# Gate, residual and row sum in one VectorE instruction, row variance on ScalarE, in the expert stage of a fused ViT block

## The diff under test

The gate and the residual go into one VectorE instruction a tile, which reads the expert's product straight from PSUM and also sums its rows. A small multiplication makes minus the mean of it. ScalarE no longer scales by the gate; it squares the centred rows with a sum for each row, and folds the division by 256 into the square root. The row statistics (`bn_stats`, `bn_aggr`) go, and so does the buffer `c_py`. VectorE and ScalarE take some pairs one step earlier than before, and `keep` comes one step earlier.

```diff
--- before.py
+++ after.py
@@ -1442,9 +1442,9 @@
             below = sb("c_below", [P, 2, 2], F32, pc)
             gk = sb("gk", [P, 4, 2], F32, pc)
             idx = sb("c_idx", [P, DEPTH, 2], I32, pc)
-            py = sb("c_py", [P, 2, 2, D], F32, pc)
+            dump = sb("c_dump", [P, 2, D], F32, pc)
             z = sb("c_z", [P, 2, 2, D], F32, pc)
-            st, mv = sb("c_st", [P, 2, 2, 6], F32, pc), sb("c_mv", [P, 2, 2, 2], F32, pc)
+            zs, nm, sq = (sb(n, [P, 2, 2], F32, pc) for n in ("c_zs", "c_nm", "c_sq"))
             ve, rs = (sb(n, [P, 2, 2], F32, pc) for n in ("c_ve", "c_rs"))
             zg = sb("c_zg", [P, 2, 2, D], F32, pc)
             res = sb("res", [P, DEPTH, 2, D], F32, pc)
@@ -1457,8 +1457,8 @@
             kmax_ready, thr_ready = (sem("c_" + s) for s in ("kmax", "threshold"))
             loaded = [sem(f"c_loaded{i}") for i in range(DEPTH)]
             sent = [sem(f"c_sent{i}") for i in range(DEPTH)]
-            (yt_ps, yt_out, mm_ps, below_s, gk_s, py_s, z_s, st_s, mv_s, ve_s, rs_s, zg_s, res_s, idx_s) = (
-                sem("c_" + s) for s in ("yT_ps", "yT", "expert_ps", "below", "gk", "py", "z", "st", "mv", "ve", "rs",  "zg", "res", "index"))
+            (yt_ps, yt_out, mm_ps, below_s, gk_s, z_s, nm_s, sq_s, ve_s, rs_s, zg_s, res_s, idx_s) = (
+                sem("c_" + s) for s in ("yT_ps", "yT", "expert_ps", "below", "gk", "z", "nm", "sq", "ve", "rs",  "zg", "res", "index"))
             blk = pc.enter_context(nc.Block(no_gpsimd_drain=True))
 
             @blk.sync
@@ -1491,23 +1491,22 @@
                     wait(act, mm_ps, k.n() - 1)
                     nc.scalar.activation(yt[:, p], ps_t[p][:], ACT.Copy).then_inc(yt_out, 1)
 
-                def weighted(k):
+                def squares(k):
                     p = k.slot(2)
-                    wait(act, mm_ps, k.n() + 1)
-                    wait(act, gk_s, k.turn(2) + 1)
-                    wait(act, z_s, k.n() - 1)
+                    wait(act, nm_s, k.n() + 1)
+                    wait(act, ve_s, k.n() - 1)
                     for i in range(2):
-                        nc.scalar.activation(py[:, p, i, :], ps_y[p][:, i, :], ACT.Copy,
-                                             scale=gk[:, k.slot(4), i:i + 1]).then_inc(py_s, 1)
+                        nc.scalar.activation(dump[:, i, :], z[:, p, i, :], ACT.Square, bias=nm[:, p, i:i + 1],
+                                             accum_out=sq[:, p, i:i + 1]).then_inc(sq_s, 1)
 
                 def dev(k):
                     p = k.slot(2)
-                    wait(act, mv_s, k.n() * 2 + 2)
+                    wait(act, sq_s, k.n() * 2 + 2)
                     wait(act, rs_s, k.n() - 1)
-                    nc.scalar.activation(ve[:, p, :], mv[:, p, :, 1], ACT.Sqrt, bias=c_eps[:]).then_inc(ve_s, 1)
+                    nc.scalar.activation(ve[:, p, :], sq[:, p, :], ACT.Sqrt, bias=c_eps[:], scale=1.0 / D).then_inc(ve_s, 1)
 
                 def step(k):
-                    for m, stage in ((k.back(4), dev), (k, y_out), (k.back(2), weighted)):
+                    for m, stage in ((k, y_out), (k.back(2), squares), (k.back(2), dev)):
                         if m.valid(PAIRS):
                             stage(m)
 
@@ -1581,7 +1580,6 @@
                     n = 2 if k.back(-1).valid(PAIRS) else 1
                     for i in range(n):
                         wait(dve, loaded[b + i], (k.turn(DEPTH) + 1) * 32)
-                    wait(dve, py_s, k.n() * 2 - 4)
                     v.tensor_tensor(below[:, 0:n], row[:, b:b + n, :, OFF_S],
                                     tile_thr[:, bass.ds(k.n() * 2, n * 2)].rearrange("p (b i) -> p b i", b=n),
                                     ALU.is_lt).then_inc(below_s, 1)
@@ -1591,20 +1589,17 @@
 
                 def residual(k):
                     b, p = k.slot(DEPTH), k.slot(2)
-                    wait(dve, py_s, k.n() * 2 + 2)
-                    v.tensor_tensor(z[:, p], py[:, p], row[:, b, :, 0:D], ALU.add).then_inc(z_s, 1)
-
-                def stats(k):
-                    wait(dve, z_s, k.n() + 1)
+                    wait(dve, mm_ps, k.n() + 1)
+                    wait(dve, gk_s, k.turn(2) + 1)
+                    wait(dve, sq_s, k.n() * 2 - 2)
                     for i in range(2):
-                        v.bn_stats(st[:, k.slot(2), i, :], z[:, k.slot(2), i, :]).then_inc(st_s, 1)
+                        v.scalar_tensor_tensor(z[:, p, i, :], ps_y[p][:, i, :], gk[:, k.slot(4), i:i + 1], row[:, b, i, 0:D],
+                                               ALU.mult, ALU.add, accum_out=zs[:, p, i:i + 1]).then_inc(z_s, 1)
 
                 def mean(k):
-                    wait(dve, st_s, k.n() * 2 + 2)
-                    wait(dve, ve_s, k.n() - 1)
-                    apart(dve, passed["dve"])
-                    for i in range(2):
-                        v.bn_aggr(mv[:, k.slot(2), i, :], st[:, k.slot(2), i, :]).then_inc(mv_s, 1)
+                    p = k.slot(2)
+                    wait(dve, z_s, k.n() * 2 + 2)
+                    v.tensor_scalar(nm[:, p, :], zs[:, p, :], -1.0 / D, None, ALU.mult).then_inc(nm_s, 1)
 
                 def scale(k):
                     p = k.slot(2)
@@ -1613,9 +1608,9 @@
 
                 def centre(k):
                     p = k.slot(2)
-                    wait(dve, mv_s, k.n() * 2 + 2)
+                    wait(dve, nm_s, k.n() + 1)
                     for i in range(2):
-                        v.scalar_tensor_tensor(zg[:, p, i, :], z[:, p, i, :], mv[:, p, i, 0:1], r_g2, ALU.subtract,
+                        v.scalar_tensor_tensor(zg[:, p, i, :], z[:, p, i, :], nm[:, p, i:i + 1], r_g2, ALU.add,
                                                ALU.mult).then_inc(zg_s, 1)
 
                 def finish(k):
@@ -1629,8 +1624,8 @@
                     last.then_inc(res_s, 1)
 
                 def step(k):
-                    for m, stage in ((k.back(3), residual), (k.back(2), keep), (k.back(3), stats), (k.back(4), scale),
-                                     (k.back(3), mean), (k.back(4), finish), (k.back(3), centre)):
+                    for m, stage in ((k.back(2), residual), (k.back(1), keep), (k.back(2), mean), (k.back(3), scale),
+                                     (k.back(2), centre), (k.back(3), finish)):
                         if m.valid(PAIRS):
                             stage(m)
 
@@ -1664,7 +1659,7 @@
                     es = [pe.value_load(tab_e[0:1, bass.ds(k.n() * 2 + i, 1)], min_val=0, max_val=NE - 1)
                           for i in range(2)]
                     wait(pe, yt_out, k.n() + 1)
-                    wait(pe, py_s, k.n() * 2 - 2)
+                    wait(pe, z_s, k.n() * 2 - 2)
                     for i, e in enumerate(es):
                         for t in range(FT):
                             mm(ps_y[p][:, i, :], yt[:, p, i, t * P:(t + 1) * P],
```

## What the kernel has to compute

```python
S, D, E, FF = 64 * 196, 256, 8, 1024
cap = S // E
h = patches(x) @ W.T + b
h = h + state_space(layernorm(h))
x1 = layernorm(h)
y1 = _ln(x1 + _mha(x1), ln1_g, ln1_b)
gates = softmax(y1 @ wg); idx = argmax(gates)
keep = rank_of_token_in_expert(idx) < cap
y = (y1 @ w1[idx] + b1[idx]) @ w2[idx] + b2[idx]     # no activation between
out = where(keep, gate_val * y, 0)
y2 = _ln(y1 + out, ln2_g, ln2_b)                     # mean and variance over 256 columns
return h + y2
```

## Where the time went without the edit

| | |
|---|---|
| median of 3 runs | 1209.47 us (1208.86 to 1212.51) |
| profiled execution | 1209.03 us, span 1207.2 us |
| busy over the span | PE 1078.9, VectorE 1005.5, GpSimd 767.9, ScalarE 723.6 us |
| busy in 1085 to 1125 us of the span | PE 30.22, VectorE 38.07, ScalarE 16.86, GpSimd 31.02 of 40 us |
| DMA engines there | 0.78 busy, 223 GB/s |
| granted TensorE clock there | 1.00 |
| row tile load | 257.5 KB each, x106, 3.2 us from issue to landing |

### Profiler output for the unedited kernel

The page is one execution under the profiler, slowest core; times in us unless marked ns, Lnnn a source line. Parts: engine busy times, 40 slices in busy tenths (PEclk is TensorE's granted clock), DMA queues, the critical chain, the costliest instruction groups (busy, mean ns, idle before and its releaser), DMA issues. The chain is left out here.

```text
span 1207.2 us, 35894 instructions
## 1 busy us (share of the span) xinstructions
PE 1078.9 (89%) x11008; PEld 1022.3 (85%) x11009; DVE 1005.5 (83%) x2829; ACT 723.6 (60%) x1616; POOL 767.9 (64%) x1055
## 2 busy tenths in 40 slices
PE   0899999999998999986999999999999977777773
PEld 0799999999998989976999999999999966666662
DVE  5388888888889898982788888888888877999997
ACT  3265656565665657553778787888877833444442
POOL 1366766666676777630466767677676771787777
PEclk9899999999999999998999999999999998999997
DMA  6444545454454556334153343333333347777772
GB/s 204 152 151 132 181 141 177 141 181 143 139 170 129 177 162 182 97 104 142 57 183 124 127 135 121 123 128 125 131 122 122 114 142 210 222 226 223 222 223 72
DMA packets 97646, 182.79 MB, mean 151 GB/s; under 512 B 12351, under 2 KB 62785, under 8 KB 96258
## 3 DMA queue, kind: packets, MB, share of 16 engines
q1 hardware_dynamic: 82820, 141.02, 39.2%
q0 software_dynamic: 13312, 39.75, 8.9%
q10 hardware_dynamic: 1440, 1.07, 0.3%
HBM read 115.04 MB, written 67.80 MB: 151 GB/s over the span
## 5 line engine op out<-in xcount | busy, mean ns | idle before, releaser
L559 POOL TENSOR_TENSOR xl<-xf,xh 128x512 fp32r<-128x512 f32 x141 | 189.3, 1370 | 172.9 <-ACT xh L472 172.9
L318 PE MATMUL ps_h<-wh,xh 128*128 128x256 f32 x588 | 166.7, 283 | 4.9 <-DVE xl L707 4.9
L318 PE MATMUL ps_h<-wh,xl 128*128 128x256 f32 x588 | 166.9, 284 | 0.0
L318 PE MATMUL ps_h<-wl,xh 128*128 128x256 f32 x588 | 166.6, 283 | 0.0
L1536 POOL DMA_INDIRECT out<-res,c_idx x106 | 123.0, 1160 | 52.5 <-issue 37.8
L1670 PE MATMUL c_ps_y<-w,yt 128*128 x424 | 112.4, 393 | 41.7 <-ACT c_py L1500 37.8
L1128 POOL DMA_INDIRECT bins<-rows,slot_i x98 | 109.8, 1120 | 60.0 <-POOL slot_i L1122 40.6
L1670 PEld LDWEIGHTS c_ps_y<-w,yt 128*128 128x128 f32 x424 | 73.2, 192 | 59.6 <-issue 52.3
L318 PE MATMUL b<-x2h,wh 128*128 128x256 f32 x392 | 119.1, 304 | 4.2 <-DVE x2l L1156 3.6
L318 PEld LDWEIGHTS ps_h<-wh,xh 128*128 128x128 f32 x588 | 113.1, 192 | 5.7 <-DVE xl L707 5.6
L318 PEld LDWEIGHTS ps_h<-wl,xh 128*128 128x128 f32 x588 | 112.1, 191 | 0.1
(11 more groups left out here) (286 smaller groups left out, 4012.4 us busy)
## 6 DMA issues: line engine op xcount, KB each, us to landing
xf<-xt SPq DMA_DIRECT2D x49, 768.0 KB, 5.1
row<-bins SPq DMA_DIRECT2D x106, 257.5 KB, 3.2
h_dram<-h1b SPq DMA_DIRECT2D x49, 256.0 KB, 5.3
x_dram<-x2o SPq DMA_DIRECT2D x49, 256.0 KB, 5.4
x<-x_dram SPq DMA_DIRECT2D x98, 128.0 KB, 2.8
rows<-h_dram SPq DMA_DIRECT2D x98, 128.0 KB
w1s<-w1t SPq DMA_DIRECT2D x6, 1024.0 KB, 7.0
w2s<-w SPq DMA_DIRECT2D x8, 516.0 KB, 6.3
```

The lines of the kernel that those rows point to most:

```text
L318: last = nc.tensor.matmul(out_ps, a, b, start=(first and i == 0), stop=(i == len(terms) - 1))
L559: last = nc.gpsimd.tensor_tensor(xl[:, p, part], xf[:, p, part], xh[:, p, part].bitcast(F32), ALU.subtract)
```

## On the chip

The edit saved 2.7% of the run time.

| | before | after |
|---|---|---|
| median | 1210.14 us | 1177.63 us |
| ratio, 95% interval | 1 | 0.9729 (0.9711 to 0.9746) |
| profiled span | 1207.2 us | 1176.0 us |
| busy in 1085 to 1125 us: VectorE | 38.07 us | 39.27 us |
| the same: ScalarE, GpSimd, PE | 16.86, 31.02, 30.22 us | 25.94, 33.54, 36.87 us |

One of the four executions of the kernel after took 2135.92 us, for which the record shows no cause; the other three took 1177.35 to 1177.80 us, and the ratio is theirs.

What follows compares the result with a forecast made beforehand. VectorE was taken to bound the expert stage: 1.68 us a pair off, 0.88 and a small product added, some 0.64 left, 0.24 held back; 0.4 us a pair, 21 us over 53 pairs, gives 1189 us, range 1178 to 1207.

Steps and rivals of the forecast that it cites:

- That VectorE bounds the stage: Expert stage: VectorE sets the pace, 3.5 us a pair of tiles, and hardly waits.
- The net of the work terms: VectorE, per pair: 1.68 us removed, 0.88 us for two fused instructions and a small mean product added, some 0.64 us left.
- the 0.24 us a pair held back: VectorE: allowance for the row sum, the source in PSUM and the mean's wait for its own engine, 0.24 us a pair.
- the 165 ns allowed: VectorE: the small product for the mean should cost about what the aggregation shows for a tiny instruction, 165 ns.
- That ScalarE has room: ScalarE drops the gate scaling, gets two squares with sum reads, 1.38 us a pair, and stays well under 3 us.
- That GpSimd follows: GpSimd waits at VectorE's pace but does a pair in 2.85 us where it catches up, so keeps up with 3.1.
- That the DMA engines might take back a few microseconds: DMA engines, 0.78 busy before, would come to nearly 0.9, which may take back a few microseconds.
- The strongest way to the other side: Accumulating instruction from PSUM costs twice the plain one, 0.88 us a pair more: pair about 3.7 us, time near 1222 us.

## Afterwards

### Why the prediction was right in direction and too cautious in size

**The main cause.** VectorE set the pace of the expert stage, and the row statistics left it. With the two statistics instructions put back as idle work that nobody reads, the pair of tiles went from 2.84 to 3.51 us and the kernel from 1177.63 to 1211.15 us, the time of before. With the statistics moved to ScalarE alone, the gate left where it was, the kernel took 1177.25 us. With the gate and the residual fused alone, and the statistics kept on VectorE, it took 1220.12 us, 0.8% longer than before.

**That VectorE bounds the stage** was right for the kernel before, as these runs show: VectorE's time went into the pair's time nearly one for one (the two instructions hold it 0.66 us, and the pair was 0.67 us longer).

**The net of the work terms** came out. The prediction took off 1.68 us a pair for the addition, the statistics and the aggregation, added 0.88 us for two fused instructions and 0.165 for the mean, and came to 0.64 us. The traces show 0.63 us a pair less, 3.469 before and 2.837 after. Part of this agreement is luck. In 40 us of the stage VectorE was idle for 1.93 us before and for 0.73 after; with the pair at 3.5 and 2.88 us in that stretch, about 0.12 us a pair of the gain is idle time that went, and 0.5 is work. The idle time stood ahead of the aggregation (4.5 us in 37 pairs, of which the profile puts only 0.7 down to the wait for the statistics), and the sum put it at nothing. On the other side, GpSimd takes back about 0.06 us a pair, which the sum did not have either: without GpSimd's index copy the pair fell by 0.69 us.

**The step that failed is the 0.24 us a pair held back** "for what no row prices: the row sum, the source in PSUM, and the wait of the mean for its own engine". Against the sum it came to 0.64 - 0.63 = 0.01 us in all. Without the row sum the kernel took 1178.72 us, so the sum is free as far as the runs show: its instruction takes 478 ns with it and 476 without, and the read of the accumulator, 82 ns, runs beside other instructions. The source in PSUM is no dearer than two sources in SBUF with a scalar from a column: the fused instruction takes 478 ns, and the last one of the pair, from SBUF, 478 as well. The mean's wait for its own engine is hardly more than the 0.88 us of the fused instructions: where no other instruction lies between, it starts 0.92 us after the first of them. The mean itself takes longer than the 165 ns allowed, 226, and most of the excess goes when GpSimd no longer copies the indices (174). 0.24 us over 53 pairs are 12.7 us, and the difference between the 20.5 us forecast and the 32.5 us measured is 12.0. A range whose lower end was the sum without the allowance, about 1209.5 - 53 x 0.64 = 1175.6 us, would have held the result; its lower end of 1178 did not.

**That ScalarE has room** was right: 25.94 us busy in 40 us after the change. It had even more room than that: with the gate scaling left on it as well it was busy for 36.39 of 40 us and the kernel was as fast.

**That GpSimd follows** was right by a narrow margin only. The prediction asked for 3.1 us a pair, and at that pace GpSimd, at 2.85 us, had room; at the pace that came about it has none. From about 1055 us on it works without a gap, 2.89 us a pair, the chain that ends last runs over it, and it finishes later behind VectorE: from VectorE's last result instruction to the end of the span it takes 8.9 us, 6.1 before. With its index copy moved to ScalarE the pair took 2.779 us in place of 2.837, and the kernel 1174.46 us.

**That the DMA engines might take back a few microseconds** did not come about, as far as the waits show. Their busy share rose to 0.90 as forecast, with 273 GB/s, but the index copies waited 3.1 us for row loads in all, where they had waited 2.8.

**The strongest way to the other side**, a fused instruction at twice the price, was not there. What could have led to a slower kernel is another thing: the fusion makes VectorE's residual longer, 0.90 us from it to the statistics where it had been 0.72, and only the departure of the statistics pays for that.

### What to carry to other kernels

Where one engine is busy without a gap, count its work by the spacing of starts in the timeline, and count to the end of an instruction where the next one needs its result; idle time ahead of a group that goes may go with it. An allowance for unknown costs is better put into the range than into the likeliest time. A change of two parts is worth taking apart: here one part is the whole gain and the other, by itself, a loss. When the bound engine gets faster, look at who has no gap left behind it: that engine holds the next few microseconds.

### What the runs showed of the hardware

The traces fit GpSimd and VectorE holding each other up, on tiny instructions too. In the kernel after, the product that makes the mean of two columns takes 0.17 us in one step and 0.33 us in another, and in the latter it ends to the hundredth with a GpSimd send (both at 1107.12 us); the index copy on GpSimd, 0.20 us when VectorE has finished at the end of the stage, takes 0.39 us and ends 0.04 us behind VectorE's result instructions, step after step. With the copy moved off GpSimd the mean's product came down from 226 to 174 ns on average. The runs show what the copy on GpSimd costs, about 0.06 us a pair; which resource the two share was not isolated.

The Trainium skill ("SBUF — State Buffer", section "Who interferes with whom") states that the two engines share one port pair as an exclusive lock, that a VectorE instruction with two SBUF inputs contends with a GpSimd instruction that reads SBUF, and that `tensor_scalar`, where its operands allow it, can enter a mode that contends with GpSimd too. The trace agrees with it in the two places just told, without proving it: the copy that reads SBUF ends behind an instruction with two SBUF inputs (0.04 us), and the `tensor_scalar` ends with a send.

The addition with a constant factor and both tensors in SBUF took 418 ns, the fused one with the gate from a column and its first tensor in PSUM 478 ns. The result instruction, with a factor from a column and both tensors in SBUF, also takes 478 ns, so the 60 ns go with the factor and not with PSUM in these rows; a run that changes the factor alone was not made.
